# Two VectorE-bound stages of a decoder: Mamba input products to GpSimd, key decays of the heads to VectorE, beta by ScalarE

## What was changed

Four moves. The Mamba input product goes from VectorE to GpSimd, and ScalarE writes the decays to PSUM banks instead of SBUF, from where the scan reads them. The key decays of the heads go from GpSimd to VectorE, each behind the query decay of its level. Beta is no longer multiplied in on GpSimd: the rows of beta are transposed once, the raw values are transposed early in the step, and ScalarE scales each of the eight chunks by its column of beta as it copies them out, into one of two buffers. The first join's rows go to one PSUM bank, and leave it in one operation instead of four.

```diff
@@ Mamba, ScalarE and VectorE and GpSimd
+                act.wait_ge(s["dt_done"], 3 + l)
...
-                        act.activation(mb_da[:, e, :].rearrange("p (b t) -> p b t", b=B)[:, :, 1:],
+                        act.activation(pb(4 * l + 2 * e, 2).rearrange("p (b t) -> p b t", b=B)[:, :, 1:],
...
-            def drive(unit):
...
-                wait(dve, "scan_done", unit - EH + 1)
-                chain(dve.tensor_tensor(mb_dbu[:, e, :], mb_du[:, l, e, :], mb_B[:, n % 2, :], ALU.mult))
...
+                if n == 0 and e == 0:
+                    wait(dve, "yacc_done", 2 * l)
+                    dve.memset(pb(4 * l, 4).rearrange("p (k t) -> p k t", t=T)[:, :, 0:1], 0.0).then_inc(s["dt_done"], 1)
                 dve.wait_ge(s["da_done"], unit + 1)
-                dve.tensor_tensor_scan(mb_st[:, e, :], mb_da[:, e, :], mb_dbu[:, e, :], 0.0, ALU.mult, ALU.add
+                dve.wait_ge(s["driven"], unit + 1)
+                dve.tensor_tensor_scan(mb_st[:, e, :], pb(4 * l + 2 * e, 2), mb_dbu[:, e, :], 0.0, ALU.mult, ALU.add
                                        ).then_inc(s["scan_done"], 1)
-                if unit + 1 < 2 * DS * EH:
-                    drive(unit + 1)
...
+            for unit in range(2 * DS * EH):
+                l, n, e = unit // (DS * EH), unit // EH % DS, unit % EH
+                if e == 0:
+                    pool.wait_ge(s[f"bc_in{n % 2}"], 32 * (l * DS // 2 + n // 2 + 1))
+                wait(pool, "scan_done", unit - EH + 1)
+                pool.tensor_tensor(mb_dbu[:, e, :], mb_du[:, l, e, :], mb_B[:, n % 2, :], ALU.mult
+                                   ).then_inc(s["driven"], 1)
@@ heads: key decays, now on VectorE behind query_decays of every level (0 to 6)
-                pool.wait_ge(s["p_mm"], h * 7 + n + 1)
-                pool.tensor_tensor(v, v, hi, ALU.mult).then_inc(s["fk_ev"], 1)
+                dve.wait_ge(s["p_mm"], h * 7 + n + 1)
+                dve.tensor_tensor(v, v, hi, ALU.mult).then_inc(s["fk_ev"], 1)
@@ heads: beta on the values
-            def scaled_values(h):
...
-                pool.tensor_tensor(k_vb, k_qkv[:, 2, :], k_beta, ALU.mult).then_inc(s["vb_done"], 1)
...
+            act.wait_ge(s["fa_mm"], 4)
+            act.activation(b_cols.rearrange("p c h -> p (c h)"), ps[:, 4, 0:NCH * H], ACT.Copy
+                           ).then_inc(s["brow_sb"], 1)
...
-            def values_copied(h):
+            def values_scaled(h, slot):
+
                 act.wait_ge(s["vt_mm"], h + 1)
-                wait(act, "d1_mm", h)
-                act.activation(k_vt.rearrange("p c v -> p (c v)"), pb(6, 2), ACT.Copy).then_inc(s["vt_sb"], 1)
+                act.wait_ge(s["brow_sb"], 2)
+                wait(act, "d1_mm", h - 1)
+                for c in range(NCH):
+                    i = act.activation(k_vt2[slot][:, c, :], pb(6, 2)[:, c * DK:(c + 1) * DK], ACT.Copy,
+                                       scale=b_cols[:, c, h:h + 1])
+                i.then_inc(s["vt_sb"], 1)
@@ heads: first join's rows, VectorE
-                for r in range(NR):
-                    b = slice(r * BLK, (r + 1) * BLK)
-                    i = dve.tensor_scalar(k_y[b, :, 0:BASE], pb(r)[b, 0:P].rearrange("p (c i) -> p c i", i=BASE),
-                                          small[b, BLK:BLK + 1], None, ALU.mult)
-                i.then_inc(s["y_ev"], 1)
+                dve.tensor_scalar(k_y[:, :, 0:BASE], pb(0)[:, 0:P].rearrange("p (c i) -> p c i", i=BASE),
+                                  small[:, BLK:BLK + 1], None, ALU.mult).then_inc(s["y_ev"], 1)
```

More of the change, by code:

```diff
@@ L186, in build @@
         k_beta, k_gate, k_rn, k_d, k_ab = m(N), m(N), m(2, N), m(N), m(N)
-        k_khat, k_vb, k_tot = m(N), m(N), m(N)
+        k_khat, k_tot, b_cols = m(N), m(N), m(NCH, H)
         k_qhat = k_qkv[:, 0, :]
@@ L192, in build @@
         k_ntc = [m(NCH, 2, BLK), m(NCH, 2, BLK)]
-        k_vt, k_s, k_rh, k_dl = m(NCH, DK), m(B, DK), m(B, DK), m(NCH, DK)
+        k_vt2, k_s, k_rh, k_dl = [m(NCH, DK), m(NCH, DK)], m(B, DK), m(B, DK), m(NCH, DK)
         k_o, k_on = m(N), m(N)
@@ L207, in build @@
             pads_set aneg_set in_mm in_sb conv_done u_done xp_mm xp_sb bc_out dt_mm dt_abs dt_r dt_ln dt_done
-            bc_in0 bc_in1 scan_done da_done yc_done ya_mm yacc_done da_zero
+            bc_in0 bc_in1 scan_done da_done yc_done ya_mm yacc_done driven
             silu_done gate_done
@@ L215, in build @@
             fa_mm fa_sb brow_sb brow_out kpad_set head_in tail_in beta_in hp_mm hp_sb hconv hsilu hsq hss hlog hrn
-            hd_max hd_ln hd_sp hd_done hg_mm hg_done b_khat b_kb b_kq vb_done nt_zero nd_ev nb_out nb_in bl_done xb_out xu_in
+            hd_max hd_ln hd_sp hd_done hg_mm hg_done b_khat b_kb b_kq nt_zero nd_ev nb_out nb_in bl_done xb_out xu_in
             p0_mm p0_ev p_mm p_ev fq_ev fk_ev y_mm y_ev z_mm z_ev vt_mm vt_sb kt_mm kt_sb d0_mm d0_sb s_mm s_sb
@@ L362, in beta @@
                 wait(sp, "b_kb", h)
-                wait(sp, "vb_done", h)
                 sp.dma_start(k_beta, beta_dram[h:h + 1, :].partition_broadcast(P)).then_inc(s["beta_in"], 16)
@@ L620, in front_project @@
                     pe.wait_ge(s["head_in"], h * 16 + 16)
-                    wait(pe, "vt_sb", h - 1)
-                    if h == 1:
-                        pe.wait_ge(s["hlog"], 2)
+                    wait(pe, "hlog", h * 2)
                 elif n == 0:
@@ L634, in front_decay @@
                 pe.wait_ge(s["hp_sb"], h * 3 + 2)
-                wait(pe, "o_log", h - 2)
+                wait(pe, "vt_sb", h)
                 halves(6, "hp_mm", [(w_head[:, HFB:HFB + P], f_T)])
@@ L646, in values_across @@
             def values_across(h):
-                pe.wait_ge(s["vb_done"], h + 1)
+                pe.wait_ge(s["hsilu"], h * 3 + 3)
                 if h + 1 < H:
-                    pe.wait_ge(s["hlog"], (h + 1) * 2 + 2)
-                else:
-                    pe.wait_ge(s["o_log"], h - 1)
+                    pe.wait_ge(s["hp_sb"], (h + 1) * 3 + 2)
+                wait(pe, "o_log", h - 1)
                 for c in range(NCH):
                     mm = pe.transpose(ps[:, 6 + c // 4, (c % 4) * C:(c % 4 + 1) * C],
-                                      k_vb[:, c * C:(c + 1) * C], ident[:])
+                                      k_qkv[:, 2, c * C:(c + 1) * C], ident[:])
                 mm.then_inc(s["vt_mm"], 1)
@@ L672, in post_norm @@
                 else:
+                    pe.wait_ge(s["hlog"], min(h + 3, H) * 2)
                     pe.wait_ge(s["vt_sb"], min(h + 2, H))
@@ L691, in self_products @@
                 if h == 0:
-                    pe.wait_ge(s["brow_sb"], 1)
+                    pe.wait_ge(s["brow_sb"], 2)
                 pe.wait_ge(s["b_khat"], h + 1)
@@ L745, in join16_y @@
                         b = slice(r * BLK, (r + 1) * BLK)
-                        mm = pe.matmul(ps[b, r, c * BASE:(c + 1) * BASE], k_ntc[slot][b, c, 0, :],
+                        mm = pe.matmul(ps[b, 0, c * BASE:(c + 1) * BASE], k_ntc[slot][b, c, 0, :],
                                        k_x[b, c, r * BLK:r * BLK + BASE], start=True, stop=True)
@@ L799, in join64_z, with first_values @@
                 mm.then_inc(s["z_mm"], 1)
-            def first_values(h):
+            def first_values(h, slot):
                 pe.wait_ge(s["z_ev"], h * 3 + 3)
@@ L805, in first_values @@
                 for b in range(B):
-                    mm = pe.matmul(ps[:, 0, b * C:(b + 1) * C], k_up[:, 2 * b, :], k_vt[:, 2 * b, :],
+                    mm = pe.matmul(ps[:, 0, b * C:(b + 1) * C], k_up[:, 2 * b, :], k_vt2[slot][:, 2 * b, :],
                                    start=True, stop=True)
@@ L854, in step @@
                     post_norm(h - 1)
+                if 0 <= h + 1 < H:
+                    values_across(h + 1)
                 if 0 <= h < H:
@@ L883, in step @@
                 if 0 <= h < H:
-                    first_values(h)
+                    first_values(h, slot)
                 if 0 <= h + 1 < H:
@@ L894, in step @@
                     pair_products(h + 1, 1 - slot, 6)
-                    values_across(h + 1)
                 if 0 <= h < H:
@@ L915, in _ @@
                                    start=(k == 0), stop=(k == KD - 1))
+            mm.then_inc(s["fa_mm"], 1)
+            pe.wait_ge(s["brow_sb"], 1)
+            for c in range(NCH):
+                mm = pe.transpose(ps[:, 4, c * H:(c + 1) * H], b_rows[0:H, c * C:(c + 1) * C], ident[0:H, 0:H])
             mm.then_inc(s["fa_mm"], 1)
@@ L1015, in _ @@
             act.wait_ge(s["dt_done"], 2)
-            act.wait_ge(s["da_zero"], 1)
             for l in range(2):
+                act.wait_ge(s["dt_done"], 3 + l)
                 for n in range(DS):
@@ L1117, in front_copy @@
                 else:
-                    wait(act, "vb_done", h)
+                    wait(act, "vt_mm", h)
                 pos = (2, 1, 3)[n]
@@ L1248, in step @@
                     post_ln(h - 1)
```

(53 more changed lines are left out.)

## The computation

```python
# Mamba, 2 layers x 16 states n x 2 halves e of the 256 channels = 64 units of 128 x 1024
def step(state, xs):
    d_t, B_t, C_t, u_t = xs
    dA = exp(d_t[..., None] * A)
    state = state * dA + (d_t * u_t)[..., None] * B_t[:, None, :]
    y_t = einsum('ben,bn->be', state, C_t)
    return state, y_t

# gated delta attention, per head; 4 sequences x 256 steps, DK = DV = 128
def step(S, inp):
    qt, kt, vt, gt, bt = inp
    S = S * gt[..., None]
    pred = einsum('bhk,bhkv->bhv', kt, S)
    delta = (vt - pred) * bt[..., None]
    S = S + kt[..., None] * delta[:, :, None, :]
    o = einsum('bhk,bhkv->bhv', qt, S)
    return S, o
```

## Baseline

| | us |
|---|---|
| profiled execution, its own time | 2247.13 |
| span of its trace | 2245.3 |
| busy in the span: TensorE / VectorE / ScalarE / GpSimd | 1529.4 / 1486.7 / 1000.1 / 358.1 |
| 60 to 390 us (Mamba): VectorE / GpSimd busy of 330 | 283.87 / 0.29 |
| one Mamba unit: input product / scan / product with C | 1.199 / 2.283 / 1.225 |
| from scan to scan of neighbouring units, at 200 us | 4.58 |
| B or C row, from issue to landing, min / median / max, 190 to 240 us | 3.3 / 4.1 / 5.0 |
| 1500 to 1700 us (heads): TensorE / VectorE / ScalarE / GpSimd busy of 200 | 164.86 / 185.26 / 154.69 / 51.73 |
| key decay on GpSimd, 512 elements, mean of 84 | 1.466 |

### Its profile

One profiled execution on the slowest core, in us unless ns is written; L12 is line 12 of the kernel. 1 busy time (PEld: TensorE's weight loads), 2 busy tenths in 40 slices (PEclk: granted clock), 3 DMA queues, 4 the chain that ended last, 5 costly groups with the idle time before them and its releaser, 6 DMA issues.

```text
span 2245.3 us, 37188 instructions
## 1 busy us (share of the span) xinstructions
PE 1529.4 (68%) x15840; PEld 899.4 (40%) x15840; DVE 1486.7 (66%) x2122; ACT 1000.1 (45%) x1162; POOL 358.1 (16%) x254
## 2 busy tenths in 40 slices
PE   3425555660445999961658888888888788876497
PEld 0101111120323555521235555555555555554257
DVE  6669999949541111123388999999999999973411
ACT  3232222211201333310656777777777777744320
POOL 0000000000062000054022222222222222230000
PEclk9957868785677999985988999999999999988697
DMA  6312333310123555522011122111111221111000
GB/s 225 136 40 94 112 104 120 113 38 0 48 80 125 166 173 171 165 90 67 19 43 44 48 48 48 34 44 45 48 48 44 48 48 46 31 40 30 0 0 19
DMA packets 168085, 159.33 MB, mean 71 GB/s; under 512 B 74968, under 2 KB 139928, under 8 KB 166384
## 3 DMA queue, kind: packets, MB, share of 16 engines
q1 hardware_dynamic: 163312, 144.36, 21.4%
q0 software_dynamic: 4608, 12.59, 1.8%
HBM read 118.84 MB, written 38.08 MB: 70 GB/s over the span
## 4 chain that ended last, share of the span: by engine, by line
PE 31%; DVE 25%; issue 8%; ACT 8%; POOL 4%; DMA 2%; SPq 0%; POOLq 0%; DVEq 0%; ACTq 0%
PE ps L523 6%; PE ps L610 6%; DVE arena L1661 5%; DVE arena L1591 4%; PE ps L573 3%; PE ps L935 3%; PE ps L572 2%; DVE y_acc L1726 2%; DVE y_acc L1724 2%; POOL arena L1838 2%; POOL xe_scratch L1831 2%; PE ps L717 1%; ACT arena L1125 1%; PE ps L948 1%; PE ps L942 1%
## 5 line engine op out<-in xcount | busy, mean ns | idle before, releaser
L470 PE MATMUL ps<-arena,ident 128*128 128x512 f32 x256 | 173.8, 816 | 172.4 <-DVE arena L1428 172.4
L1865 POOL TENSOR_TENSOR arena<-arena 128x512 f32<-128x512 f32 x112 | 163.9, 1464 | 620.2 <-PE ps L717 555.8
L610 PE MATMUL ps<-x_T,arena 128*128 128x512 f32 x384 | 181.3, 616 | 31.4 <-ACT arena L1125 15.9
L1553 DVE TENSOR_TENSOR arena<-arena,ps 48x384 f32<-48x384 f32 x32 | 17.8, 556 | 265.1 <-PE ps L523 265.1
L1661 DVE TENSOR_TENSOR arena<-arena 128x1024 f32<-128x1024 f32 x112 | 181.4, 1619 | 5.8 <-PE ps L722 4.9
L1591 DVE SCALAR_TENSOR_TENSOR arena<-arena,par 128x1024 f32<-128x1024 f32 x96 | 135.2, 1409 | 64.7 <-ACT arena L1125 63.0
L470 PEld LDWEIGHTS ps<-arena,ident 128*128 128x128 f32 x256 | 54.0, 233 | 292.3 <-DVE arena L1428 189.0
L1021 ACT ACTIVATE arena<-arena,a_neg 128x1020 f32<-128x1020 f32 x64 | 73.2, 1145 | 215.9 <-DVE arena L1422 215.8
L1422 DVE TENSOR_TENSOR_SCAN arena<-arena 128x1024 f32<-128x1024 f32 x64 | 146.1, 2283 | 1.5 <-ACT arena L1021 1.5
L523 PE MATMUL ps<-arena 128*128 128x384 f32 (+1 forms) x384 | 135.0, 502 | 2.0 <-ACT arena L1074 1.0
L1831 POOL DMA_INDIRECT xe_scratch<-x_tok,arena x48 | 48.4, 1008 | 472.0 <-DVE arena L1527 457.6
(11 more groups left out here) (287 smaller groups left out, 3484.8 us busy)
## 6 DMA issues: line engine op xcount, KB each, us to landing
arena<-bc_scratch SPq DMA_DIRECT2D x64, 512.0 KB, 4.5
arena<-diag_scratch SPq DMA_DIRECT2D x32, 512.0 KB, 5.4
arena<-in_w_gu SPq DMA_DIRECT2D x34, 368.0 KB, 3.1
xe_scratch<-arena SPq DMA_DIRECT2D x12, 1024.0 KB, 5.2
arena<-xe_scratch SPq DMA_DIRECT2D x32, 384.0 KB, 3.7
ye_scratch<-arena SPq DMA_DIRECT2D x32, 384.0 KB, 2.7
arena<-in_w_d SPq DMA_DIRECT2D x34, 256.0 KB, 3.1
arena<-beta_scratch SPq DMA_DIRECT2D x16, 512.0 KB, 4.0
```

What stands on the lines that cost most here:

```text
L470: mm = pe.matmul(ps[:, 4 * (1 - l) + 2 * e + hf, :], ident[:], mb_yc[:, e, hf * HALF:(hf + 1) * HALF], start=(n == 0), stop=(n == DS - 1))
L610: mm = pe.matmul(ps[:, bank + hf, :], w, x[:, hf * HALF:(hf + 1) * HALF], start=(n == 0), stop=(n == len(lhs_rhs) - 1))
L1865: pool.tensor_tensor(v, v, hi, ALU.mult).then_inc(s["fk_ev"], 1)
```

## On the chip

Change in run time: +1.1%.

The kernel after takes 2273.07 us, median of four runs (2271.31 to 2277.96), against 2250.08 us before: ratio 1.011, 95% interval 1.0086 to 1.0134. It is 23 us slower, where 64 us faster was forecast. The profiled execution took 2272.52 us, its trace spans 2270.7 us.

What follows compares the result with a forecast made beforehand. The prediction took VectorE to bound both touched stages, the Mamba scans and the head loop. Its sum was 2250 - 37 (Mamba) - 29 (heads) = 2184 us, stated as 2186 us, range 2145 to 2225.

Steps and rivals of the forecast that it cites:

- Net about 1.8 us a head, 29 us over 16: Head loop: key decays add 4.3 us a head on VectorE; about 5 us of waits and 1.1 us of evictions go.
- A gain of 37 us: Mamba scans: 4.58 us a unit falls to 4.0 over 64 units, above a floor of about 3.55 us.
- a delay of 1 us on every second read-out: Mamba scans: every second GpSimd product starts late, as B and C rows land late, and holds up a read-out about 1 us.
- The 4.1 us: Mamba scans: the B and C rows land 4.1 us or more after their load is issued.
- The port: VectorE beside GpSimd: an SBUF-only pair of operations waits about 1.1 us per 512 GpSimd columns; a PSUM operand does not.
- Beta on the values: Head loop: beta on the values no longer waits for a broadcast; ScalarE's eight scaled evictions have slack; no separate size given.
- The way to slower that was named: Mamba: GpSimd wins the port at scan ends; units run in series at 5.87 us, 83 us more; slower given 0.05.

## Review

### Why the prediction was wrong

**The main cause.** The last of a head's seven key decays was put behind the small inverse and the last query decay in VectorE's in-order queue. TensorE, in order too, needs it for the key transposes, and behind those stand the next head's projection and this head's outputs. TensorE waited 6.3 us a head there (62.7 us over ten heads; 98.9 us in all). With this one operation earlier in the same queue the kernel took 2209.6 us instead of 2273.1; with it back on GpSimd 2208.1 us; and moved alone, in the kernel before, to that late place on VectorE, it made 2325.9 us out of 2250.2.

**The step that failed.** The prediction's "Net about 1.8 us a head, 29 us over 16" took the change in VectorE's busy time for the change in the head's period, on the ground that VectorE was busy 185 of 200 us. The sum itself was about right: with the last key decay put earlier, the heads' change is worth 24 us (2233.8 us with the change to the Mamba part alone, 2209.6 us with both), and the traces have 56.2 us a head against 57.7. But a sum of busy times holds only while nothing else is made to wait, and where in the queue the seven decays land was never asked. Six stand behind the query decay of their level, which TensorE awaits anyway. The seventh had no such neighbour: its query decay was free to be late, the key decay was not. VectorE's busy share fell from 185 to 167 of 200 us while the period rose from 58.0 to 60.4 us.

**What the wait cost beyond itself, and what not.** In the one head read in detail, at 1500 us, the granted clock of TensorE was 1.00 before the gap, 0.50 in its last 3 us and in the 3 us behind it, so the work fell from the 2.4 to the 1.2 GHz level: four transposes took 1.12 instead of 0.60 us, the projection 4.69 instead of 3.67 us, 1.5 us more on top of a 6.5 us gap. The other heads from 1300 to 1900 us show it too: each key transpose took 417 to 477 ns there, against 272 or 273 before. The Trainium skill, page "TensorE: Matmul & The Clock Gate", section "HAM oscillation — how this bites in real kernels", says that gaps in TensorE's work bring its clock down; the trace agrees, 0.50 against 1.00. The loop does not lose these 8 us in full, though: a head took 60.4 us, against 56.2 with the operation earlier. By the busy shares of those 600 us (TensorE busy 80.0% and 84.5%) TensorE was idle about 12.1 us a head against 8.7, so nearly half of the new wait only took the place of waits that it would have had elsewhere.

**Mamba: mechanism right, size off.** A gain of 37 us was forecast; the scans' stretch shrank by 20 us and ended 24 us earlier, and the Mamba part alone took 2233.8 us against 2248.9, 15 us off. The prediction assumed a delay of 1 us on every second read-out (the product with C behind each scan). In the trace 27 of 64 fell on a GpSimd product and were listed with 2.64 to 3.23 us instead of 1.22, 1.75 us more in the mean, and the unit took 4.34 us instead of 4.0. The reason was the one given, the late landing of the rows, and the B row is enough: with it alone loaded earlier the unit took 3.55 us and the kernel 2181.1 us. The 4.1 us that the prediction called the least time from issue to landing was the median; the least was 3.3.

**The port.** The prediction's premise was that a VectorE operation with two operands in SBUF and a GpSimd product hold each other up, and that one with an operand in PSUM runs beside it. It held. Query decays fell from 1618 to 1229 ns once GpSimd had gone, and the scan kept its 2.28 us beside GpSimd. The Trainium skill, page "SBUF — State Buffer", section "Who interferes with whom", states that a VectorE instruction with two SBUF inputs contends with a GpSimd instruction that reads SBUF, that one with at most one such input does not outside VectorE's two-port modes, and that the order of issue decides which one blocks; the trace agrees, with 2.70 us for a read-out of 1.22 us that came 0.7 us after a GpSimd product of 2.34 us.

**Beta on the values** was held harmless, and no harm showed. With the values scaled on GpSimd and copied late as before, but all else changed, the kernel took 2280.8 us against 2273.1 with ScalarE's eight scaled evictions, with overlapping intervals. The late key decay was in both; without it the values were not tested by themselves.

**The way to slower that was named,** GpSimd ahead of the read-out at each scan's end and 2304 us, did not happen: the loss came in the heads.

### What to carry to other kernels

When work moves between engines, add up the busy time, and then ask for every moved operation what it now stands behind, and which engine stops in its queue until it is done. In a group of alike operations the last one is often the one awaited by somebody else; place it by its reader, not by its neighbours. And where two engines share a port, when the second one starts matters as much as how long it runs: a product that starts in mid-scan, when its row lands, costs more than the same product released by the scan's end.

### What the runs showed of the hardware

- Released by the same scan's end, the read-out on VectorE went ahead of GpSimd's product, and the product queued behind it (with the B rows loaded early all 64 read-outs took 1.22 or 1.23 us): four products in a row took 13.76 us, 3.44 us each, of which about 1.1 us is the read-out and 2.3 us the product itself (2.34 us where it came first). That order cost VectorE nothing. The other order, GpSimd first by 0.2 us when its row landed late, made a read-out of 1.22 us one of 3.23.
- A scan over 1024 columns takes 2.28 us whether its decays come from SBUF or from PSUM.
- The drain behind the last head (from the last head's `begin_queries` to the end of the residual additions) grew by about 11 us in the kernel after and by 10 us with the last key decay back on GpSimd, but by only 1 us with the change to the Mamba part alone, so it comes with the change to the heads. TensorE's granted clock there was lower (0.54 to 0.82 in windows of 15 or 20 us, against 0.60 to 0.99 before, in windows of 20 or 24 us); why was not tested and stays open.
